# Causal zeros by GpSimd selects, row maxima masked on TensorE and reduced a bank at a time

**Profiler page.** How to read it: one execution, slowest core, us unless ns; L and a number is a source line. 1 busy time by engine, 2 the same in 40 slices (tenths; PEclk the granted TensorE clock), 3 DMA queues, 4 the chain that set the end, 5 groups by cost and what they waited for, 6 DMA issues and landing times.

```text
span 1124.1 us, 28133 instructions
## 1 busy us (share of the span) xinstructions
PE 965.0 (86%) x8044; PEld 702.9 (63%) x8045; DVE 841.3 (75%) x3016; ACT 491.1 (44%) x1031; POOL 427.5 (38%) x374
## 2 busy tenths in 40 slices
PE   3679998988889989899797885999999999999940
PEld 1244654646546546466464563889898898888830
DVE  3646788788687887887976876777777777777737
ACT  3046454544544545455456551343333434333314
POOL 8305335364273453644537502223232332323221
PEclk9689998998999989989898976999999999999975
DMA  4751201303204123032034301233232322323247
GB/s 149 168 162 50 63 23 65 108 20 96 80 20 144 48 64 109 1 107 65 20 133 174 128 19 58 42 46 52 45 54 47 47 48 46 52 46 52 47 94 242
DMA packets 70122, 85.29 MB, mean 76 GB/s; under 512 B 18504, under 2 KB 61000, under 8 KB 69000
## 3 DMA queue, kind: packets, MB, share of 16 engines
q1 hardware_dynamic: 55728, 62.29, 18.9%
q0 software_dynamic: 14304, 21.90, 10.4%
HBM read 48.13 MB, written 35.91 MB: 75 GB/s over the span
## 4 chain that ended last, share of the span: by engine, by line
PE 71%; DVE 12%; DMA 5%; SPq 4%; issue 3%; ACT 2%; POOL 2%; DVEq 0%; ACTq 0%; POOLq 0%
PE st L1230 8%; PE sm L1230 8%; PE sm L1241 8%; PE pv L1241 8%; PE ms L1011 6%; PE st L1051 6%; PE sm L1092 5%; PE pv L1071 5%; PE ms L1119 3%; PE ms L1147 3%; PE ms L990 2%; PE ms L1121 2%; PE st L1053 2%; PE ms L1218 2%; DMA arena_a<-max_row 1%
## 5 line engine op out<-in xcount | busy, mean ns | idle before, releaser
L1447 DVE CUSTOM_DVE_ANT_0 junk<-sm,mask_ts 128x512 bf16<-128x512 f32 (+3 forms) x512 | 223.0, 486 | 62.6 <-PE sm L1092 58.3
L905 ACT ACTIVATE arena_b<-st 128x512 f32<-128x512 f32 x320 | 186.4, 597 | 173.1 <-PE st L1053 169.2
L802 POOL DMA_INDIRECT sums<-arena_b x70 | 111.0, 1585 | 291.8 <-DVE arena_b L1703 254.1
L1092 PE MATMUL sm<-arena_a 128*128 128x512 f16 (+3 forms) x512 | 126.8, 325 | 47.5 <-DVE maxes L1447 34.7
L1051 PE MATMUL st<-arena_a 128*128 128x384 f16 (+3 forms) x512 | 138.1, 313 | 12.3 <-DMA arena_a<-max_row 6.9
L1683 DVE TENSOR_TENSOR arena_b<-arena_b 128x256 f16<-128x256 f32 x280 | 119.8, 428 | 9.6
L1681 DVE CAST arena_b<-arena_b 128x256 f16<-128x256 f32 x280 | 87.2, 311 | 41.9 <-ACT arena_b L965 39.7
L777 POOL DMA_INDIRECT slots<-res,slot_i x64 | 64.7, 1012 | 139.1 <-DVE slot_i L1437 122.1
L965 ACT ACTIVATE arena_b<-st,arena_b 128x256 f32<-128x256 f32 x140 | 66.2, 473 | 117.3 <-PE st L1230 106.2
L1230 PE MATMUL st<-arena_b,arena_a 128*128 128x256 f16 x840 | 115.6, 275 | 1.8 <-DVE arena_b L1657 1.8
L965 ACT ACTIVATE arena_b<-sm,arena_b 128x256 f32<-128x256 f32 x140 | 66.3, 473 | 115.6 <-PE sm L1230 83.0
(11 more groups left out here) (247 smaller groups left out, 1701.1 us busy)
## 6 DMA issues: line engine op xcount, KB each, us to landing
arena_b<-slots SPq DMA_DIRECT2D x37, 260.0 KB
arena_a<-w SPq DMA_DIRECT2D x5, 1024.0 KB, 9.0
arena_b<-x_tr SPq DMA_DIRECT2D x8, 512.0 KB, 3.7
q_rows<-arena_b SPq DMA_DIRECT2D x32, 128.0 KB
k_rows<-arena_b SPq DMA_DIRECT2D x32, 128.0 KB
arena_a<-q_rows SPq DMA_DIRECT2D x32, 128.0 KB
arena_a<-k_rows SPq DMA_DIRECT2D x32, 128.0 KB
res<-x_tok POOLq DMA_DIRECT2D x8, 512.0 KB, 3.9
```

What stands on the lines that cost most here:

```text
L802: pool.indirect_dma_start(sums, bass.IndirectOffsetOnAxis(ap=token_now[:, 1 - par, m:m + 1], axis=0), y_out[1 - par][:, m, :], None, compu ...
L905: act.activation(probs[:, q, :], st_ps[piece % 2][:, :], ACT.Exp, scale=SCORE_SCALE).then_inc(exp_done, 1)
L1092: last = pe.matmul(sm_ps[piece % 3][:, at:at + width], qs[:, j, tile * P:(tile + 1) * P], ks[:, p, j, 0:width], start=m == 0, stop=True, s ...
L1447: last = dve.tensor_tensor_reduce(junk[:, piece % 3, at:at + width], sm_ps[piece % 3][:, at:at + width], mask_ts[:, T - width:T], 1.0, NEG ...
```

**Timings so far.**

- measured, median of 3: 1125.78 us
- the profiled execution's own time: 1125.72 us
- its span in the profile: 1124.1 us, 28133 instructions
- TensorE matmul busy (PE): 965.0 us, 86%
- VectorE busy (DVE): 841.3 us, 75%
- ScalarE busy (ACT): 491.1 us, 44%
- GpSimd busy (POOL): 427.5 us, 38%
- L1447, masked maxima on VectorE, 512 instructions: 223.0 us, 486 ns each
- L1053, mask matmuls on TensorE, 512 instructions: 98.3 us, 226 ns each
- L905, exponentials, 320 instructions: 186.4 us, 597 ns each

**Reference program.**

```python
scores = jnp.einsum('bhtd,bhsd->bhts', q, k) * scale
causal = jnp.triu(jnp.ones((T, T), dtype=bool), 1)
scores = jnp.where(causal, -jnp.inf, scores)
attn = jax.nn.softmax(scores, axis=-1)
seq_out = jnp.einsum('bhts,bhsd->bhtd', attn, v)
...
write_lines = exterior(w1, w2)            # per head: 6 products of 4-vectors
outer = Jw[..., :, None] * Jw[..., None, :]
M_cumsum = jnp.cumsum(outer * decay_inv[None, :, :, None, None], axis=2)
...
x = _layernorm(x + attention(x))
x = _layernorm(x + ffn(x))                # top 2 of 4 experts, gelu
```

**Modification.** The mask matmul after every score matmul is gone; the exponential takes unmasked scores, and GpSimd then writes zeros above the diagonal of the 128 x 128 diagonal blocks of `probs` by `affine_select`, four blocks in one instruction, 16 instructions a batch. The value matmuls wait for that (`masked`) and no longer for the exponential itself. For the maxima, TensorE adds the mask to a bank by one matmul of 128 or 256 columns, and VectorE reduces the whole bank to four maxima of 128 columns by one `tensor_reduce`; four small instructions then join the maxima of a batch. The maxima of a step stand in stages 0 to 9, where they stood in 1 to 10. GpSimd's other work, one block at the end of its list before, is cut into pieces among the stages, and the load of the residual goes from GpSimd's queue to SyncE's.

```diff
-        10: [("first_weights", 4), ("memory", 4), ("first_weights", 5), ("maxima_rows", 0)],
+        10: [("maxima_rows", 0), ("first_weights", 4), ("memory", 4), ("first_weights", 5)],
...
-    maxima = {1: 3, 2: 5, 3: 6, 4: 2, 5: 3, 6: 6, 7: 5, 8: 5, 9: 3, 10: 2}
+    maxima = {0: 3, 1: 5, 2: 6, 3: 2, 4: 3, 5: 6, 6: 5, 7: 5, 8: 3, 9: 2}
...
+    def after(stage, *more):
+        at = order.index(stage) + 1
+        order[at:at] = more
+
+    for n in range(12):
+        last = (4, 8, 10)[n % 3] + 10 * (n // 3) - 1
+        after(("scores", last), ("mask", n))
+    after(("lines_in", 3), ("exterior", 0), ("exterior", 1))
+    for n in range(2, 9):
+        after(("scores", 8 + n), ("exterior", n))
+    after(("mask", 4), ("own", 0))
+    for n in range(1, 9):
+        after(("scores", 18 + n), ("own", n))
+    after(("mask", 9), ("value_bias", 0))
+    after(("mask", 10), ("row_bias", 0))
+    after(("mask", 11), *(("scatter", n) for n in range(2 * C)))
...
+            def load_residual(b, par):
+                sp.dma_start(res_of[par][:, :, 0:D], x_tok[bass.ds(value(b), 1), :, :, :].rearrange("o p c d -> p (o c) d")).then_inc(res_in[par], 16)
...
+                if ab:
+                    if t:
+                        sp.wait_ge(x1_out_s, n_of(16 * (i - 1)))
+                        sp.wait_ge(x1t_ready, n_of(4 * (i - 1)))
+                        sp.wait_ge(scattered, n_of(128 * (i - 1)))
+                        n_of.stand(i)
+                    load_residual(i, par)
...
+                def mask(n):
+
+                    g, cls = n // 3, n % 3
+                    pool.wait_ge(exp_done, n_of(40 * b + 10 * g + (4, 8, 10)[cls]))
+                    n_of.stand(i)
+                    if cls < 2:
+                        diagonals = [probs[:, 4 * cls:4 * cls + 4, at:at + P] for at in ((0,), (0, 3 * P))[cls]]
+                    else:
+                        diagonals = [probs[:, 8:10, :].rearrange("p q (m t) -> p (q m) t", m=2)[:, :, 0:P]]
+                    for diagonal in diagonals:
+                        last = pool.affine_select(out=diagonal, in_=diagonal, compare_op=ALU.is_ge, fill=0.0, base=0,
+                                                  pattern=[[0, 4], [1, P]], channel_multiplier=-1)
+                    last.then_inc(masked, 1)
+
...
+                def scatter(n):
+                    if n == 0:
+                        pool.wait_ge(routed, n_of(i - 1))
                         n_of.stand(i)
-                        load_residual(i, par)
+                    pool.indirect_dma_start(slots, bass.IndirectOffsetOnAxis(ap=slot_i[:, par, n // C, n % C:n % C + 1], axis=0),
+                                            res_of[par][:, n % C, :], None).then_inc(scattered, 16)
+
+                run({"split": split_next, "mask": mask, "exterior": exterior, "own": own, "value_bias": value_bias, "row_bias": row_bias,
+                     "scatter": scatter}, i, ab, c, t)
...
-                        pe.matmul(out[:, at:at + width], ks[:, h % 2, h // 2, s * P:(s + 1) * P], qs[:, h // 2, s * P:T],
-                                  start=m == 0, stop=False, skip_group_check=True)
-                        last = pe.matmul(out[:, at:at + P], ident_b[:, :], mask_st[:, :], start=False, stop=True, skip_group_check=True)
+                        last = pe.matmul(out[:, at:at + width], ks[:, h % 2, h // 2, s * P:(s + 1) * P], qs[:, h // 2, s * P:T],
+                                         start=m == 0, stop=True, skip_group_check=True)
...
-                    pe.wait_ge(exp_done, n_of(40 * b + 10 * g + (4, 8, 10)[cls]))
+                    pe.wait_ge(masked, n_of(12 * b + n + 1))
...
+                    out = sm_ps[piece % 3]
                     for m, (p, tile, at) in enumerate(maxima_blocks[piece % 5]):
                         width = (tile + 1) * P
-                        last = pe.matmul(sm_ps[piece % 3][:, at:at + width], qs[:, j, tile * P:(tile + 1) * P], ks[:, p, j, 0:width],
-                                         start=m == 0, stop=True, skip_group_check=True)
-                    last.then_inc(sm_ready, 1)
+                        pe.matmul(out[:, at:at + width], qs[:, j, tile * P:(tile + 1) * P], ks[:, p, j, 0:width],
+                                  start=m == 0, stop=False, skip_group_check=True)
+                    if piece % 5 < 2:
+                        pe.matmul(out[:, 3 * P:4 * P], mask_st[:, :], ident_b[:, :], start=False, stop=True, skip_group_check=True).then_inc(sm_ready, 1)
+                    else:
+                        both = out[:, 2 * P:4 * P].rearrange("p (m s) -> p m s", m=2) if piece % 5 < 4 else \
+                            out[:, :].rearrange("p (m n s) -> p m n s", m=2, n=2)[:, :, 1, :]
+                        pe.matmul(both, mask_st[:, :], ident_b[:, :].unsqueeze(1).broadcast_to([P, 2, P]),
+                                  start=False, stop=True, skip_group_check=True).then_inc(sm_ready, 1)
...
-                    pe.wait_ge(sm_read, n_of(40 * i + 40))
+                    pe.wait_ge(maxes_done, n_of(4 * i + 4))
...
-                    n_of.stand(i)
-                    for m, (p, tile, at) in enumerate(maxima_blocks[piece % 5]):
-                        width = (tile + 1) * P
-                        col = 32 * p + 4 * (piece // 5) + tile
-                        last = dve.tensor_tensor_reduce(junk[:, piece % 3, at:at + width], sm_ps[piece % 3][:, at:at + width], mask_ts[:, T - width:T],
-                                                        1.0, NEG, ALU.add, ALU.max, maxes[:, col:col + 1])
-                    last.then_inc(sm_read, 1)
+                    dve.tensor_reduce(maxes_of_blocks[:, piece // 5, piece % 5, :], sm_ps[piece % 3][:, :].rearrange("p (m s) -> p m s", s=P),
+                                      AX.X, ALU.max).then_inc(sm_read, 1)
+
+                def maxima_of_rows(_):
+
+                    dve.wait_ge(sm_read, n_of(40 * i + 40))
+                    if later(i, 1):
+                        dve.wait_ge(mt_ready, n_of(2 * i))
+                    by_tile = maxes[:, :].rearrange("p (a j n) -> p a j n", a=2, n=C)
+                    by_piece = maxes_of_blocks[:, :, :, :].rearrange("p j q m -> p q j m")
+                    halves = maxes_of_blocks[:, :, 4, :].rearrange("p j (a m) -> p a j m", a=2)
+                    dve.tensor_reduce(by_tile[:, :, :, 3], by_piece[:, 0:2, :, :], AX.X, ALU.max).then_inc(maxes_done, 1)
+                    dve.tensor_reduce(by_tile[:, :, :, 2], by_piece[:, 2:4, :, 0:3], AX.X, ALU.max).then_inc(maxes_done, 1)
+                    dve.tensor_reduce(by_tile[:, :, :, 1], halves, AX.X, ALU.max).then_inc(maxes_done, 1)
+                    dve.tensor_copy(by_tile[:, :, :, 0], by_piece[:, 2:4, :, 3]).then_inc(maxes_done, 1)
```

More of the change, by code:

```diff
@@ L256, in attention_and_ffn @@
         mask_st = sb("mask_st", [P, P], BF16)
-        mask_ts = sb("mask_ts", [P, T], F32)
         before = sb("before", [P, P], BF16)
@@ L303, in attention_and_ffn @@
         gated = sb("gated", [P, C], F32)
-        junk = sb("junk", [P, 3, T], BF16)
+        maxes_of_blocks = sb("maxes_of_blocks", [P, NP2, 5, C], F32)
         maxes = sb("maxes", [P, 64], F32)
@@ L355, in attention_and_ffn @@
         rows_out = [sem(f"rows_out{m}") for m in range(4)]
-        sm_ready, mt_ready, sm_read, mrow_done, mrow_in = map(sem, ("sm_ready", "mt_ready", "sm_read", "mrow_done", "mrow_in"))
-        st_ready, exp_done, pv_done, o_evac = map(sem, ("st_ready", "exp_done", "pv_done", "o_evac"))
+        sm_ready, mt_ready, sm_read, maxes_done, mrow_done, mrow_in = map(sem, ("sm_ready", "mt_ready", "sm_read", "maxes_done", "mrow_done", "mrow_in"))
+        st_ready, exp_done, masked, pv_done, o_evac = map(sem, ("st_ready", "exp_done", "masked", "pv_done", "o_evac"))
         vm_ready, v_done, mv_done, ln_ready, ln_done = map(sem, (
@@ L398, in run @@
                 parts[stage] = t
+            parts["scatter"] = t
             parts["memory_scores"], parts["last_memory_scores"] = t and at != B + 1, at == B
@@ L634, in _ @@
             pool.memset(mask_st[:, :], 0.0).then_inc(pool_chain, 1)
-            pool.memset(mask_ts[:, :], 0.0).then_inc(pool_chain, 1)
-            pool.wait_ge(pool_chain, 3)
+            pool.wait_ge(pool_chain, 2)
             pool.affine_select(out=ident[:, :], in_=ident[:, :], compare_op=ALU.not_equal, fill=1.0, base=0,
@@ L653, in _ @@
             pool.memset(k_st[0][:, :, :, :].bitcast(F32), 0.0).then_inc(zeroed, 1)
-            pool.affine_select(out=mask_ts[:, T - P:T], in_=mask_ts[:, T - P:T], compare_op=ALU.is_ge, fill=NEG, base=0,
-                               pattern=[[-1, P]], channel_multiplier=1).then_inc(masks_set, 1)
             pool.affine_select(out=mask_st[:, :], in_=mask_st[:, :], compare_op=ALU.is_ge, fill=NEG, base=0,
@@ L699, in later_constants @@
                 pool.tensor_copy(token[:, :], lane[:, :]).then_inc(route_set, 1)
-            def load_residual(b, par):
```

(83 more changed lines are left out.)

**Effect.** New time over old: 1.0609, so slower.

The changed kernel takes 1195.41 us (median, 1191.63 to 1196.43) beside 1126.0 us for the kernel before on the same chip: a ratio of 1.0609, 95% interval 1.0594 to 1.0624. It is 69 us slower. The profiled execution has a span of 1190.4 us, and the last exponential stands at 701 us where it stood at 638 us; what follows it, 489 us, is 3 us longer than before.

What follows compares the result with a forecast made beforehand. It took nearly full TensorE to bound the attention steps, the gain limited by its waits for VectorE, about 35 us over eight steps; with 20 of these back it forecast 1106 us, between 1084 and 1130, 0.74 faster.

Steps and rivals of the forecast that it cites:

- TensorE gains nothing by itself: Attention steps: 64 mask matmuls a step (3.8 us) give way to 40 costing about 3 to 4 us, with 24 fewer weight loads.
- VectorE saves 58 us: Maxima on VectorE: 36 us a step becomes 28 plus 1 for joining, about 7 us less a step, 58 over eight.
- 20 us of TensorE's waits for banks come back: Maxima matmuls waiting for VectorE to free a bank, 23.8 us in 360, about 35 over eight steps; 20 expected back.
- The join was costed by its length: Joining a batch's maxima on VectorE was put at another 1 us a step, beside 28 us for the 40 reductions.
- The selects are hidden: GpSimd's 16 selects a step, 0.7 us each, 11 us a step, stand one stage ahead of their readers; most hidden.
- The way to the slower side that was named: Selects queue behind GpSimd's products; TensorE waits 0.4 us before value matmuls at 96 groups, costing 38 us, ending about 1144 us.

**Why the prediction was wrong.**

The forecast was a gain of 20 us from a VectorE relieved of masked maxima; the kernel lost 69 us. The main cause is that the change took hardly any work off the engines that set the pace, and put in front of the in-order TensorE two results that stood late in the lists of two other engines: the joined maxima of a batch, for which it waits 3.7 us a step, and the last select, 1.8 us. Two additions of GpSimd, which the change put among the selects, made both later: with these two moved to where GpSimd idles, the waits were 2.1 and 0.3 us. With them moved and VectorE's join right behind the last reduction, the kernel took 1142.84 us with every new instruction still in it, 1.0178 times the kernel before, against 1195.41 us and 1.0609: 4.3 of the 6.1 per cent, 49 of the 69 us, were order. (A step is the pipeline's turn for one batch, 73.3 us before and 83.3 us after; differences between runs are taken from their ratios to the kernel before on the same chip.)

**TensorE gains nothing by itself: right.** Counted at full clock it works 63.2 us a step before and 63.5 after. The masks that left the scores came back in the maxima, column for column.

**VectorE saves 58 us: the mis-sized term.** The sum took 486 ns for a masked maximum and 83 ns for the read of its accumulator, one after the other. In the trace they overlap. VectorE of the kernel before, 426:428 us:

```profile
426.69 0.56 DVE L1447 CUSTOM_DVE_ANT_0 junk<-sm,mask_ts 128x384 bf16<-128x384 f32 x1
427.17 0.08 DVE L1447 DVE_READ_ACCUMULATOR2_ANT maxes<- 128x1 f32 x1
427.17 0.29 DVE L1447 CUSTOM_DVE_ANT_0 junk<-sm,mask_ts 128x128 bf16<-128x128 f32 x1
```

The read starts before the first maximum has ended, and the next maximum starts with it. For that line alone, with its busy time as a union of spans, the kernel before has (from and to, length, busy, instructions with the reads, then granted clock and DMA)

```profile
0.00:700.00 700.00, 224.36 (x1024) 0.91 0.27 83
```

and the kernel after, for its reductions,

```profile
0.00:760.00 760.00, 210.25 (x320) 0.89 0.25 77
```

so 14 us were saved, not the 64 of eight steps of 36 less 28 us, and the four joining instructions, which overlap too (0.50 us together a step), take 4 of them back. VectorE did not get lighter at all: over the whole kernel it was busy for 841.3 us before and 855.4 us after, and of these 14 us more, 11 are one conversion that got longer beside GpSimd (the last section shows it).

**20 us of TensorE's waits for banks come back: wrong.** These waits were 23.8 us in the 360 us from 180 us on, 25.9 us after the change, and 25.5 us with the join and the additions moved. (They bounded the gain at about 35 us over eight steps; at 73.3 us a step it is 39.) What holds the banks there is, by the timeline, not only the length of a reduction but what stands between two of them. VectorE after the change, 430:480 us:

```profile
430.86 0.69 DVE L1486 TENSOR_REDUCE maxes_of_blocks<-sm 128x4 f32<-128x512 f32 x1
431.46 0.62 DVE L1365 SCALAR_TENSOR_TENSOR rs<-rs 128x4 f32<-128x4 f32 x1
432.12 0.55 DVE L1362 TENSOR_TENSOR rs<-rs 128x4 f32<-128x4 f32 x1
432.59 0.68 DVE L1486 TENSOR_REDUCE maxes_of_blocks<-sm 128x4 f32<-128x512 f32 x1
...
435.04 1.13 DVE L1365 SCALAR_TENSOR_TENSOR rs<-rs 128x4 f32<-128x4 f32 x1
...
438.15 0.15 DVE L1365 SCALAR_TENSOR_TENSOR rs<-rs 128x4 f32<-128x4 f32 x1
```

Layer-norm instructions of four elements fill as much time between the reductions as the reductions take, and they stayed. They are that long beside GpSimd's line products and selects, and end with them; the last one shown runs when GpSimd has nothing to do. GpSimd, 392:478 us:

```profile
432.62 3.54 POOL L790 TENSOR_TENSOR outer<-lines,t 128x576 f32<-128x576 f32 x3
436.24 1.16 POOL L797 TENSOR_TENSOR outer<-outer,delta 128x576 f32<-128x576 f32 x1
442.67 0.64 POOL L751 TENSOR_SCALAR_AFFINE_SELECT arena_b<-arena_b 128x512 f32<-128x512 f32 x1 [5.28 <-ACT arena_b L941]
```

In the kernel before they were as long (789 and 690 ns on average for two of them in these 360 us). No run took them out, so their part in the waits for banks is not measured.

**The join was costed by its length, not by its place.** It was put down as 1 us of VectorE a step. It stands at the head of a stage, but VectorE reaches that stage 6.2 us after the last reduction, behind the ranking and four memory sums, while TensorE gets there earlier and waits 3.7 us. About 1.6 us of this are not the place but GpSimd: with its additions moved and the join left where it was, the wait was 2.1 us. In the kernel before no instruction stood there: the transposes waited for the last maximum itself, 0.4 us in 360.

```profile
PE sm L1107 <- DVE maxes L1447: 0.4, 2, 0.2
```

Moving the join right behind the last reduction, with nothing else changed, ended that wait and gave 1162.25 us, 30 us less.

**The selects are hidden: right for most, wrong for the last and for what they push.** The way to the slower side that was named, 0.4 us before each of 96 groups of value matmuls, was not the way it went: TensorE waits for one select a step, the last, 1.8 us, behind a 2.35 us addition that stood ahead of it on GpSimd. The other addition ran over VectorE's cast ahead of the join and made it 2.04 us long. With both additions behind the ninth group of selects, in idle time, and the join where the change has it, the kernel took 1166.22 us, 25 us less. Without any select, and with the mask matmuls back on TensorE, it took 1151.67 us in spite of 3.4 us more work a step.

**Idle time was priced once and cost more.** TensorE's granted clock falls around such waits: in each of six steps (waits for the join that end between 210 and 627 us), a stretch at the low clock begins within 1.6 us of the end of that wait. Windows of the kernel after: from and to, length, TensorE busy, granted clock, DMA share and GB/s:

```profile
441.00:459.50 18.50, 18.20 (x162) 1.00 0.38 117
459.50:463.50 4.00, 0.33 (x4) 1.00 0.22 63
463.50:465.00 1.50, 1.46 (x15) 1.00 0.00 0
465.00:468.40 3.40, 3.40 (x17) 0.50 0.02 5
```

After 18 us of nearly full work at 2.4 GHz it stands for 4 us, and soon after runs 3.4 us at 1.2 GHz. Per step the time at the low clock rose from 6.8 to 14.8 us, and 3.1 of the 10.1 us by which a step grew are that.

What is left open: with both moves the kernel still takes 1.0178 of the time before. Taking the maxima a stage earlier, alone in the kernel before, costs 1.0076. The remaining per cent was not taken apart; TensorE idles 8.8 us a step with both moves and 7.7 in the kernel before with its maxima a stage earlier, and works the same.

**What to carry to other kernels.**

A new instruction that an in-order engine waits for is priced by when its own engine reaches it: look up in the timeline what stands between its last input and its place in the list, and put it right behind that input. Take what an instruction costs from the union of spans over a busy stretch, not from the sum of mean durations. When work is cut up and spread over an idle engine, look at which instruction it will run over on the engine beside it, and keep long instructions out from in front of the short one that the bottleneck waits for.

**What the runs showed of the hardware that was not expected.**

A conversion of 8 numbers per partition to int32 on VectorE took 2.04 us where it ran beside a GpSimd addition of 1024 columns, and 0.17 us where it did not. The groups by form, first the kernel before,

```profile
L1437 DVE CAST slot_i<-slot_k 128x8 int32<-128x8 f32 x8 | 1.4, 171 | 0.3
```

then the kernel after:

```profile
L1480 DVE CAST slot_i<-slot_k 128x8 int32<-128x8 f32 x8 | 12.6, 1578 | 0.3
```

The instruction began 0.33 us after the addition and ended 0.03 us behind it (460.64 and 460.61 us): it waited for the whole of it, as if what the two share were held for an instruction at a time. With the addition elsewhere it was 171 ns again. It is not this conversion alone. With the join moved ahead and the additions left, a product of four numbers per partition ran so:

```profile
447.46 2.29 DVE L1474 TENSOR_TENSOR res<-gk,res 128x4 f32<-128x4 f32 x1
447.38 2.35 POOL L806 TENSOR_TENSOR arena_a<-arena_a,mem_b 128x1024 f32<-128x1024 f32 x1
```

In the change the same product takes 0.17 us: there it begins at 457.63 us, 0.03 us ahead of a select of GpSimd. With the maxima put back in their old stages, a copy of 16 numbers, the last of the join, took 2.24 us beside an addition; TensorE's wait that it ends was 4.7 us a step.

Of the conversion, the Trainium skill says the same, on the page "SBUF — State Buffer", section "Who interferes with whom": a cast can use the port pair that VectorE shares with GpSimd, and the one that comes second is blocked until the other's instruction is done. The trace agrees, with 2.04 us for 0.17.
